# LayerNorm issued a sequence and a half ahead, x transposed into the FFN's PSUM bank, and the token mix folded into TensorE weights

**Trace summary.** How to read it: one execution, slowest core, us unless ns; L and a number is a source line. 1 busy time by engine, 2 the same in 40 slices (tenths; PEclk the granted TensorE clock), 3 DMA queues, 4 the chain that set the end, 5 groups by cost and what they waited for, 6 DMA issues and landing times.

```text
span 969.6 us, 17944 instructions
## 1 busy us (share of the span) xinstructions
PE 916.9 (95%) x5820; PEld 777.4 (80%) x5820; DVE 863.8 (89%) x1378; ACT 741.1 (76%) x3105; POOL 602.6 (62%) x511
## 2 busy tenths in 40 slices
PE   6899999999999999999999999999999999999996
PEld 5588787888888788787887888888887887878885
DVE  5798998989989898998989989899898989989896
ACT  5777878788787877778788787887878778787771
POOL 1485666757567485665757567485674856567583
PEclk9999999999999999999999999999999999999998
DMA  4212313213222222313213222122313213122131
GB/s 117 101 54 88 121 45 121 89 45 121 88 78 88 89 77 88 114 53 110 98 46 120 67 98 88 64 102 88 109 56 110 75 69 121 48 107 88 45 110 55
DMA packets 41004, 83.67 MB, mean 86 GB/s; under 512 B 3528, under 2 KB 32592, under 8 KB 32720
## 3 DMA queue, kind: packets, MB, share of 16 engines
q1 hardware_dynamic: 40912, 82.53, 24.1%
HBM read 77.80 MB, written 4.72 MB: 85 GB/s over the span
## 4 chain that ended last, share of the span: by engine, by line
PE 55%; DVE 27%; ACT 11%; issue 4%; POOL 2%; DMA 1%; POOLq 0%; ACTq 0%; DVEq 0%
PE PJ L429 25%; PE OUT L472 9%; PE SC L573 7%; PE OUT L480 6%; DVE r_sig L871 5%; PE SC L460 5%; ACT vp L715 3%; POOL att L1147 2%; ACT xn L631 2%; DVE p_q L968 2%; DVE own L1010 2%; DVE total L1017 2%; DVE woT L920 2%; ACT wqk_in L701 2%; DVE own L998 1%
## 5 line engine op out<-in xcount | busy, mean ns | idle before, releaser
L701 ACT ACTIVATE wqk_in<-PJ 128x128 f32<-128x128 f32 x1008 | 266.1, 293 | 13.4 <-PE PJ L429 11.9
L701 ACT ACTIVATION_READ_ACCUMULATOR wqk_in<-PJ 128x1 f32 x1008 | 225.8, 225 | 0.0
L1147 POOL TENSOR_TENSOR att<-own,inv_total 64x512 f32<-64x512 f32 x64 | 94.9, 1483 | 184.6 <-DVE inv_total L1019 184.6
L429 PE MATMUL PJ<-w_hi,xT_hi 128*128 128x512 f32 x384 | 180.2, 469 | 13.9 <-ACT vp L715 12.9
L429 PE MATMUL PJ<-w_lo,xT_hi 128*128 128x512 f32 x384 | 151.7, 395 | 0.0
L429 PE MATMUL PJ<-w_hi,xT_lo 128*128 128x512 f32 x384 | 151.6, 395 | 0.0
L1114 POOL TENSOR_TENSOR wo_in<-p_q,q_decay 128x512 f32<-128x512 f32 x96 | 123.2, 1301 | 32.7 <-DVE p_q L968 32.7
L1125 POOL TENSOR_TENSOR v_lo<-wv_in,v_hi 128x512 fp32r<-128x512 f32 x96 | 123.5, 1307 | 18.8 <-ACT v_hi L653 18.8
L1104 POOL TENSOR_TENSOR wv_in<-vp,v_scale 128x512 f32<-128x512 f32 x96 | 125.3, 1324 | 11.1 <-ACT vp L715 7.4
L968 DVE TENSOR_TENSOR p_q<-p_raw,factors 128x512 f32<-128x512 f32 x128 | 117.7, 960 | 15.9 <-DMA factors<-factors_hbm 13.0
L472 PEld LDWEIGHTS OUT<-vp,attT 128*128 128x128 f32 x1024 | 125.2, 193 | 6.6 <-DVE sg L1052 1.2
(11 more groups left out here) (155 smaller groups left out, 1934.8 us busy)
## 6 DMA issues: line engine op xcount, KB each, us to landing
factors<-factors_hbm SPq DMA_DIRECT2D x64, 1024.0 KB, 4.6
xs<-in_x SPq DMA_DIRECT2D x16, 256.0 KB, 4.8
y<-in_x SPq DMA_DIRECT2D x16, 256.0 KB, 2.8
out<-y SPq DMA_DIRECT2D x15, 256.0 KB, 2.3
factors_hbm<-factorsT SPq DMA_DIRECT2D x64, 8.0 KB, 1.3
wqk_in<-in_Wq SPq DMA_DIRECT2D x1, 512.0 KB, 4.5
wqk_in<-in_Wk SPq DMA_DIRECT2D x1, 512.0 KB, 4.4
wo_in<-in_Wo SPq DMA_DIRECT2D x1, 512.0 KB, 5.0
```

The lines of the kernel that those rows point to most:

```text
L429: last = pe.matmul(pb[:, :], lhsT, rhs, start=(i == 0), stop=(i == len(hi_lo_pairs) - 1))
L701: last = act.activation(dst[:, k * HB + i, 0:D], PJ[k % 2][:, i * D:(i + 1) * D], ACT.Square, accum_out=ssq[b][:, k * HB + i:k * HB + i + 1])
L1147: pool.tensor_tensor(att[b][CH:P, :, CH:P], own[b][CH:P, :, :], inv_total[b][CH:P, :].rearrange("p (h o) -> p h o", o=1) .broadcast_to([CH ...
```

**Old kernel.**

- median of 3 runs: 968.94 us
- profiled execution, its own time: 971.35 us
- its span: 969.6 us
- busy: PE, DVE, ACT, POOL: 916.9 (95%), 863.8 (89%), 741.1 (76%), 602.6 (62%) us
- chain that ended last, by engine: PE 55%, DVE 27%, ACT 11%, issue 4%, POOL 2%
- granted TensorE clock, mean: 0.996

**Reference program.**

```python
xn = _layernorm(x, axis=-1)
s = _L0_attn_ref(xn, Wq, Wk, Wv, Wg, bg, Wo, qk_gain)     # x @ W.T per head, rms norm, scores, state
g = _silu(_L0_ffn_ref(xn, W_r, W_k, W_v, mu_r, mu_k))
x = x + s * g

# inside _L0_ffn_ref
x_prev = jnp.concatenate([jnp.zeros((B, 1, C), x.dtype), x[:, :-1, :]], axis=1)
xr = mu_r * x + (1.0 - mu_r) * x_prev
xk = mu_k * x + (1.0 - mu_k) * x_prev
r = jax.nn.sigmoid(jnp.einsum('btc,dc->btd', xr, W_r))
k = jnp.einsum('btc,dc->btd', xk, W_k)
k_act = jnp.square(jax.nn.relu(k))
out = r * jnp.einsum('btc,dc->btd', k_act, W_v)
```

**Change tried.**

- LayerNorm of sequence s + 2 is now computed during sequence s: statistics at the end of tile 1, the scale and the normalised x in tile 2. It was computed for s + 1 in tile 0.
- The transposed x goes into bank `MI` for every sequence, not into `BK[0]`. `xT_lo` is computed from PSUM instead of from SBUF, and earlier, ahead of `p_q` in tile 2. The transpose now waits for `ffn_ready`.
- The mixed inputs `xr` and `xk` are gone, with two ScalarE and two VectorE instructions of 128x512 a sequence. Instead the weights are scaled once, by mu and by 1 - mu, and TensorE adds the product of x and the product of x shifted by one token in PSUM: `r_stage` has 8 matmuls instead of 4, `k_stage` 2 instead of 1.
- The residual add `y` goes from VectorE to GpSimd, in tile 0. ScalarE reads the second half of the values before the FFN's `k_stage`, instead of after it.

```diff
         woT = sb("woT", [P, H, D])
         small_wT = sb("small_wT", [P, 3 * D + H])
+        mix_w = sb("mix_w", [P, 2, 2 * D])
         w_hi = sb("w_hi", [P, 3 * HW], F32R)
...
                 pe.wait_ge(xn_ready, s + 1)
                 for j in range(NT):
-                    last = pe.transpose(xT_bank(s)[:, j * P:(j + 1) * P], xn[par][:, j, :], ident[:, :])
+                    last = pe.transpose(MI[:, j * P:(j + 1) * P], xn[par][:, j, :], ident[:, :])
                 last.then_inc(xT_filled, 1)
             def z_stage(s, par):
-                pe.wait_ge(xhi_ready, s + 1)
+                pe.wait_ge(xlo_ready, s + 1)
                 for j in range(NT):
...
                 pe.matmul(MI[:, 0:3 * NT * H], all_ones[:, :], log_g[:, :, :, :].rearrange("p k j h -> p (k j h)"),
                           start=True, stop=True).then_inc(gates_filled, 1)
-            def r_stage(s):
-                pe.wait_ge(xrk_ready, s + 1)
+            def r_stage(s, par):
+                pe.wait_ge(mixw_ready, 1)
+                pe.wait_ge(xT_ready, s + 1)
                 pe.wait_ge(decay_ready, s + 1)
                 if s == 0:
                     pe.wait_ge(factorsT_ready, 1)
                 for j in range(NT):
-                    last = pe.matmul(MI[:, j * D:(j + 1) * D], xr[:, j * P:(j + 1) * P], small_wT[:, 0:D],
-                                     start=True, stop=True)
+                    for back in range(2):
+                        t = slice(1 - back + j * P, 1 - back + (j + 1) * P)
+                        last = pe.matmul(MI[:, j * D:(j + 1) * D], xT[par][:, t], mix_w[:, back, 0:D],
+                                         start=(back == 0), stop=(back == 1))
                 last.then_inc(r_filled, 1)
-            def k_stage(s):
+            def k_stage(s, par):
                 pe.wait_ge(rexp_ready, s + 1)
-                pe.matmul(MI[:, :], small_wT[:, D:2 * D], xk[:, :], start=True, stop=True).then_inc(k_filled, 1)
+                pe.matmul(MI[:, :], mix_w[:, 0, D:2 * D], xT[par][:, 1:1 + T], start=True, stop=False)
+                pe.matmul(MI[:, :], mix_w[:, 1, D:2 * D], xT[par][:, 0:T], start=False, stop=True).then_inc(k_filled, 1)
             def v_stage(s):
...
                 if half == 1:
                     pe.wait_ge(factorsT_ready, s * NT + j + 2)
-                elif j == 1 and s + 1 < NSEQ:
-                    pe.wait_ge(xhi_ready, s + 2)
                 pe.wait_ge(vlo_ready, s * 6 + 2 * j + half + 1)
...
                         v_stage(s)
                     if j == 2 and not last_s:
-                        pe.wait_ge(ffn_ready, s + 1)
                         z_stage(s + 1, 1 - par)
...
                     makes_p = j >= 2 and not last_s
                     if j == 0:
-                        r_stage(s)
+                        r_stage(s, par)
                     if j == 1 and not last_s:
-                        pe.wait_ge(state_ready, s * 6 + 1)
+                        pe.wait_ge(ffn_ready, s + 1)
                         xT_stage(s + 1, 1 - par)
...
             def xT_stage(s, par):
                 act.wait_ge(xT_filled, s + 1)
-                act.activation(xT[par][:, 1:1 + T], xT_bank(s)[:, :], ACT.Copy).then_inc(xT_ready, 1)
-                act.activation(xT_hi[par][:, :], xT_bank(s)[:, :], ACT.Copy).then_inc(xhi_ready, 1)
+                act.activation(xT[par][:, 1:1 + T], MI[:, :], ACT.Copy).then_inc(xT_ready, 1)
+                act.activation(xT_hi[par][:, :], MI[:, :], ACT.Copy).then_inc(xhi_ready, 1)
             def xn_hi_stage(s, par):
...
                     cols = slice(half * BANK, (half + 1) * BANK)
                     act.activation(v_hi[:, cols], v_scaled[:, cols], ACT.Copy).then_inc(vhi_ready, 1)
-
-            def mix_stage(s, par):
-                act.wait_ge(xT_ready, s + 1)
-                if s == 0:
-                    act.wait_ge(small_ready, 2)
-                need(act, xrk_ready, s)
-                act.activation(mix_r[:, :], xT[par][:, 0:T], ACT.Copy, scale=one_minus_mu[:, 0:1]).then_inc(mix_ready, 1)
-                act.activation(mix_k[:, :], xT[par][:, 0:T], ACT.Copy, scale=one_minus_mu[:, 1:2]).then_inc(mix_ready, 1)
             def gate_log_stage(s):
...
             act.wait_ge(proj_read, HEAD_P)
             p_stage(0, 0, range(HB, H), HEAD_P)
-            mix_stage(0, 0)
             for i in range(2):
...
                     if nxt:
                         squares(nb, job(s, j, 0), 2)
-                    if j == 0 and not last_s:
-                        norm_stage(s + 1)
-                    if j == 2 and not last_s:
-                        mix_stage(s + 1, 1 - par)
+                    if (s, j) == (0, 0):
+                        norm_stage(1)
+                    if j == 2 and s + 2 < NSEQ:
+                        norm_stage(s + 2)
                     if nxt:
...
                     if j == 0:
                         factorsT_stage(nb, g + 2)
-                        if not last_s:
-                            xn_stage(s + 1, 1 - par)
+                    if (s, j) == (0, 0):
+                        xn_stage(1, 1)
+                    if j == 2 and s + 2 < NSEQ:
+                        xn_stage(s + 2, par)
                     act.wait_ge(shifted_ready, g + 1)
                     act.activation(own[j % 2][:, :, :], own[j % 2][:, :, :], ACT.Exp, scale=SCALE)\
                         .then_inc(exp_ready, 1)
-                    if j == 0:
-                        k_stage(s)
                     if nxt:
                         for i in range(1 if j in V_BEFORE_EXP else 0, 2):
                             v_stage(nb, job(s, j, v_at(s, j)), i, g)
+                    if j == 0:
+                        k_stage(s)
                     if j == 1:
...
             def xlo_stage(s, par):
                 dve.wait_ge(xhi_ready, s + 1)
-                dve.tensor_tensor(xT_lo[par][:, :], xT[par][:, 1:1 + T], xT_hi[par][:, :].bitcast(F32),
+                dve.tensor_tensor(xT_lo[par][:, :], MI[:, :], xT_hi[par][:, :].bitcast(F32),
                                   ALU.subtract).then_inc(xlo_ready, 1)
-
-            def mix_stage(s, par):
-                dve.wait_ge(mix_ready, s * 2 + 2)
-                need(dve, k_filled, s)
-                dve.scalar_tensor_tensor(xr[:, :], xT[par][:, 1:1 + T], mu[:, 0:1], mix_r[:, :], ALU.mult, ALU.add)
-                dve.scalar_tensor_tensor(xk[:, :], xT[par][:, 1:1 + T], mu[:, 1:2], mix_k[:, :], ALU.mult, ALU.add)\
-                    .then_inc(xrk_ready, 1)
             def z_stage(s):
...
                 dve.wait_ge(proj_filled, 5 + h)
                 dve.tensor_copy(p_raw[0][:, h, :], PJ[h % 2][:, :]).then_inc(proj_read, 1)
-            mix_stage(0, 0)
+            dve.wait_ge(small_ready, 2)
+            for k in range(2):
+                cols = slice(k * D, (k + 1) * D)
+                dve.tensor_scalar(mix_w[:, 0, cols], small_wT[:, cols], mu[:, k:k + 1], None, ALU.mult)
+                last = dve.tensor_scalar(mix_w[:, 1, cols], small_wT[:, cols], one_minus_mu[:, k:k + 1], None, ALU.mult)
+            last.then_inc(mixw_ready, 1)
             def run(s, par, last_s):
...
                     b = j % 2
                     nxt = not (last_s and j == NT - 1)
+                    if j == 2 and not last_s:
+                        xlo_stage(s + 1, 1 - par)
                     if j == 0:
...
                         dve.wait_ge(av_done, g)
                         dve.wait_ge(g_ready, s)
+                        need(dve, y_ready, s - 1)
                         dve.tensor_tensor(sg[:, :], OUT[:, :], g_act[1 - par][:, :], ALU.mult).then_inc(sg_ready, 1)
-                    if j == 0:
-                        if not last_s:
-                            norm_stats(s + 1, 1 - par, x_loads(s, par))
-                            shift_stage(s + 1)
+                    if (s, j) == (0, 0):
+                        norm_stats(1)
+                        shift_stage(1)
+                    if j == 2 and s + 2 < NSEQ:
+                        shift_stage(s + 2)
                     if j == 1:
                         r_stage(s, 1)
                         v_stage(s)
                     if j == 2:
                         if not last_s:
-                            xlo_stage(s + 1, 1 - par)
                             z_stage(s + 1)
                         f_stage(s, 0)
                     if j == 3:
-                        if not last_s:
-                            mix_stage(s + 1, 1 - par)
                         if nxt:
...
                     if j < NT - 1:
                         state_update(s, j, 1)
-                    if j == 0 and not first:
-                        dve.wait_ge(sg_ready, s)
-                        dve.wait_ge(residual_in, s * 16)
-                        dve.tensor_tensor(y_flat, sg[:, :], y_flat, ALU.add)\
-                            .then_inc(y_ready, 1)
+                    if j == 1 and s + 2 < NSEQ:
```

(31 more changed lines are left out.)

**Estimate beforehand.** Waits were taken to run through VectorE and ScalarE in tiles 0 and 1, almost wholly TensorE in tiles 2 and 3. A loss of 2 to 4 us less perhaps 2 at the start gave about +1 us: 970 us, range 960 to 976.

**Effect.** The kernel now needs 3.5% more time.

The changed kernel took 1003.73 us (median of 4 runs, 1001.74 to 1006.08) beside 969.92 us for the kernel before (968.74 to 971.11): a ratio of 1.0349 with a 95% interval of 1.0321 to 1.0378. It is 3.5% slower, some 34 us.

What follows compares the result with a forecast made beforehand.

Steps and rivals of the forecast that it cites:

- The step that failed: Head of tile 2 to end of tile 3: waits run almost wholly through TensorE, nothing shortens them; no time was given.
- the sum: Whole kernel: 2 to 4 us lost over the sequences, perhaps 2 us given back at the start, about +1 us.
- TensorE's extra work: Tile 0, r and k stages: near 1.7 us more, mostly absorbed; 0.1 to 0.3 us a sequence left, 2 to 4 in all.
- The start: Ahead of the first scores, where two VectorE mix instructions of 1.48 us each stood: gives back perhaps 2 us.

**Why the prediction was wrong.**

The forecast was 970 us with a range up to 976; the measured time was 1003.73 us.

**The main cause.** A sequence is four tiles, each measured here from one transpose of the attention to the next. The change moved the LayerNorm of sequence s + 2 into tile 2 and put its shift at the head of VectorE's work there, ahead of the gates and the softmax. ScalarE makes `rstd` only behind the copies of the transposed attention, `v_hi` and three groups of squares, so VectorE stood idle 1.97 us, and the shift, 0.16 us before, took 1.18. The softmax started 2.01 us later in the tile than before, the exponential and ScalarE's copy of the values with it, and TensorE waited 1.63 us for that copy, where it had waited 0.19. Tile 2 went from 16.52 to 18.53 us in 14 sequences: 28 of 33 us of span. Moving the shift alone, behind the gates and the FFN's reciprocal, brought tile 2 of the changed kernel to 17.08 us and the kernel from 1003.73 to 983.19 us (each beside its own kernel before, 969.92 and 972.19). Making `rstd` earlier and leaving the shift in place brought tile 2 to 17.01 us and the kernel to 983.96 us. Each of the two takes away 22 to 23 of the 34 us without removing any work, so this part of the loss was an order of issue between two engines, not an amount of work.

**The step that failed.** The prediction said that from tile 2 to the end of tile 3 the chain runs through TensorE and that nothing in the change shortens it, and gave that stretch no term. The first half was true of the kernel before: in tile 2 TensorE was busy for 16.30 of 16.50 us. The error was to ask only whether the change shortens it. The profile after has TensorE idle for 2.0 us there (waits of 0.34 and 1.63 us), where it was 0.2 before, and tile 2, for which the sum had no term, took 2.01 us more. What was left out is a check of the new place: the shift needs `rstd`, and `rstd` stands deep in ScalarE's queue of that tile. In the timeline of before, ScalarE finishes the third group of squares 4.8 us after the tile's transpose (416.67 against 411.91), while VectorE finishes `p_q`, the work behind which the shift was put, 3.4 us after it (415.32).

**What was right: tiles 0, 1 and 3.** The prediction took TensorE's extra work as about 1.7 us a sequence, filling the gaps ahead of the next transpose so that it comes 0.5 us later, most of it given back at the head of tile 2, with 0.1 to 0.3 us left. Measured: the r stage 0.89 us longer, the k stage 0.86, tile 0 +0.43 us, tile 1 -0.26, so 0.17 us left. With the products of the shifted x left out of the changed kernel, tile 0 took 13.07 instead of 14.10 us and the kernel 991.23 us. The extra matmuls are 12 us of the loss in this sense, but the LayerNorm's departure from tile 0 had gained 8 us to pay for most of them (13.67 to 13.07 us, 14 times; the kernel before with the LayerNorm alone moved shows the same 13.07). That tile 3 gains nothing was right too: it lost two VectorE instructions of 1.53 us and stayed at 13.95 us. Not all of the loss is the shift's place: with it moved the kernel is still 1.1% slower than before, 11 us, of which tile 2 is 8 (14 x 0.56) and tiles 0 and 1 some 3.

**The start.** 2 us were to come back where two mix instructions of VectorE, 1.48 us each in the mean, stood ahead of the first scores. At the start they took only 0.75 us each, and the chain of waits went past them, through ScalarE's two mix instructions (0.71 and 0.61 us). The matmul that opens the first scores came at 36.31 us instead of 37.44, 1.1 us earlier. The doubled r stage right behind the scores took 0.89 us of that back, and the first transpose of the attention came at 46.77 us instead of 46.99: 0.2 us. Without the products of the shifted x it came at 46.09.

**The price of 1 us for a tiny instruction.** While the shift took 1.18 us (430.53 to 431.71) GpSimd ran an instruction that ended at 431.68. Where GpSimd was idle the shift took 0.10 to 0.16 us. The nearer the end of GpSimd's instruction it started, the less it took: 1.00 us with `rstd` made earlier, 0.69 in two sequences with the shift moved and the products of the shifted x left out, 0.40 with the LayerNorm alone moved. The Trainium skill, on the page "SBUF — State Buffer", section "Who interferes with whom", says that a VectorE instruction with two inputs in SBUF contends with a GpSimd instruction that reads SBUF, and that the port pair they share is an exclusive lock. The trace agrees: both operands of the shift are in SBUF, and in all four cases it ends 0.02 to 0.03 us after GpSimd's instruction. No run changed GpSimd's instructions themselves, so the hold is read from coincident ends and not isolated.

**What stays open.** With the shift moved behind the gates and the reciprocal, tile 2 is 17.08 us and not 16.52. TensorE then waits 0.73 us for ScalarE's copy of the values instead of 0.19, and VectorE's sign change of the gates and addition to `f_exp` take 0.74 and 1.55 us, where the medians of the kernel before are 0.19 and 1.27; GpSimd is running in both. With the products of the shifted x left out as well, tile 2 was 16.55 us where that addition (0.41 us) and the mask's (0.69) went through at once, 17.08 where only the first was long (1.54), and 17.95 where both were (1.55 and 1.57). That makes such holds the likely rest, though no run removed them. The addition started 0.01 us after GpSimd's instruction both where it took 0.41 and where it took 1.55 us; why, the trace does not show.

**What to carry to other kernels.**

When an instruction is moved off a crowded stretch, work out its new place as carefully as the old: find where in the other engine's queue its input is made, and compare that time with the time at which this engine would reach it. Put an instruction that nobody needs soon behind those that feed the critical engine, not at the head of the tile. A stretch in which TensorE hardly idles can't be shortened by taking load off other engines, but one late link in its neighbours makes it longer at once; and if TensorE is spared or given work, only the part that its gaps don't absorb counts (1.75 us of matmuls a sequence cost 0.77 here).

**What the hardware showed.**

- A VectorE instruction of 4 elements per partition took 0.10 to 0.16 us while GpSimd was idle and 0.40 to 1.18 us when it started during a GpSimd instruction of 1.3 to 1.5 us, ending 0.02 to 0.03 us after that one; one of 512 elements took 0.41 or 1.55 us, another 0.69 or 1.57. Within one kernel the same tile so lasted 16.55 or 17.95 us.
- On the kernel before with the LayerNorm alone moved, pauses of TensorE of 2.59 to 2.63 us were followed, in 13 of 14 sequences, by at least 3.4 us at a granted clock of 0.50 (1.2 GHz), with products 0.43 us apart instead of 0.23; the mean clock of the run was 0.971. In the remaining one, with a pause of 2.59 us, the clock stayed at full speed, and tile 2 took 19.08 us instead of 20.4. Pauses of 1.63 us in the changed kernel left its mean at 0.995. A late link can so cost more than its own delay.
